# Group norm and channel attention: ScalarE's passes and copies in another order, one value pass given to VectorE

## The edit

ScalarE's steady order in the outputs takes `x4` ahead of the products `p` and `h3` behind them, and `x8` is appended there. In the slots the first three copies stand without a pass between them, and then `h6`, `h7`, `h8` stand behind each second copy, and the exponential behind the eighth copy. GpSimd does subtraction 5 ahead of the norms' power. VectorE does two of its four early statistics pieces ahead of `spread` (a multiply of the scores, L831) instead of behind it. In the first round `x2` moves from ScalarE to VectorE (`v2`, behind the copy `z`), and GpSimd's third subtraction waits for VectorE accordingly.

```diff
-ACT_A = {0: ["h6"], 1: ["h7"], 3: ["x8"], 4: ["h8"], 6: ["exp"], 11: ["v"], 14: ["m"]}
-ACT_B = ["x0", "x1", "x2", "h0", "h1", "t2", "t0", "t1", "h2", "x3", "h3", "p", "x4", "h4", "x5", "h5", "x6", "x7"]
-POOL_B = ["power", 0, 1, 2, 3, 4, "norms", 5, 6, 7, 8]
+ACT_A = {2: ["h6"], 4: ["h7"], 6: ["h8"], 7: ["exp"], 11: ["v"], 14: ["m"]}
+ACT_B = ["x0", "x1", "x2", "h0", "h1", "t2", "t0", "t1", "h2", "x3", "x4", "p", "h3", "h4", "x5", "h5", "x6", "x7", "x8"]
+POOL_B = ["power", 0, 1, 2, 3, 4, 5, "norms", 6, 7, 8]
-VEC_B = {..., 17: ["spread", "bn", "bn", "bn", "bn"]}
+VEC_B = {..., 17: ["bn", "bn", "spread", "bn", "bn"]}
-FIRST_ACT_B = ["h0", "h1", "x2", "h2", "t2", "t0", "t1", "x3", "p", "h3", "x4", "h4", "x5"]
+FIRST_ACT_B = ["h0", "h1", "h2", "t2", "t0", "t1", "x3", "p", "h3", "x4", "h4", "x5"]
-FIRST_VEC_B = {0: ["var", "gram", "wm", "v0", "v1", "z", "t2", "t0"],
+FIRST_VEC_B = {0: ["var", "gram", "wm", "v0", "v1", "z", "v2", "t2", "t0"],
-BY_VECTOR_1 = 2
+BY_VECTOR_1 = 3
-                        elif what in ("v0", "v1"):
+                        elif what in ("v0", "v1", "v2"):
                             second_value(int(what[1]))
```

More of the change, by code:

```diff
@@ L70 @@
 PE_B = {0: ["gram"], 1: ["sums"], "in 4": ["w0"], "in 7": ["w1"], 11: ["scores"], 13: ["squares"]}
-ACT_A = {0: ["h6"], 1: ["h7"], 3: ["x8"], 4: ["h8"], 6: ["exp"], 11: ["v"], 14: ["m"]}
-ACT_B = ["x0", "x1", "x2", "h0", "h1", "t2", "t0", "t1", "h2", "x3", "h3", "p", "x4", "h4", "x5", "h5", "x6", "x7"]
-POOL_B = ["power", 0, 1, 2, 3, 4, "norms", 5, 6, 7, 8]
+ACT_A = {2: ["h6"], 4: ["h7"], 6: ["h8"], 7: ["exp"], 11: ["v"], 14: ["m"]}
+ACT_B = ["x0", "x1", "x2", "h0", "h1", "t2", "t0", "t1", "h2", "x3", "x4", "p", "h3", "h4", "x5", "h5", "x6", "x7", "x8"]
+POOL_B = ["power", 0, 1, 2, 3, 4, 5, "norms", 6, 7, 8]
 VEC_A = {0: ["soft_in"], 3: ["soft_out"], 7: ["v"], 11: ["m0"], 13: ["m1"], 17: ["stats"]}
-VEC_B = {0: ["gram"], 1: ["var"], 3: ["z"], 5: ["t2"], 7: ["t0", "t1"], 10: ["lo"], 13: ["norms"], 17: ["spread", "bn", "bn", "bn", "bn"]}
+VEC_B = {0: ["gram"], 1: ["var"], 3: ["z"], 5: ["t2"], 7: ["t0", "t1"], 10: ["lo"], 13: ["norms"], 17: ["bn", "bn", "spread", "bn", "bn"]}
 FIRST_PE_A = {17: ["sums"]}
```

## The computation

```python
# x: (16, 192, 48, 48) f32, 8 heads, d = 24, n = 2304
g = group_norm(x, 32 groups, eps 1e-5)          # no weights
qkv = tokens(g) @ w_qkv                         # (16, 2304, 576)
q, k, v = split(qkv)
q = q / max(norm over n, 1e-12)
k = k / max(norm over n, 1e-12) * temperature
attn = softmax(k^T q)                           # (d x d) for each head
out = (v @ attn) @ w_out + b_out
return x + out
```

## Where the time went without the edit

| | before |
|---|---|
| time, median of 3 (lowest to highest) | 363.25 us (363.08 to 363.44) |
| the profiled execution: time, span | 362.67 us, 360.9 us |
| busy: TensorE, VectorE, ScalarE, GpSimd | 88%, 79%, 67%, 40% |
| mean of one slot copy (L610) | 481 ns |
| mean of one value pass (L563), one high pass (L572) | 1027 ns, 1028 ns |
| mean of one subtraction on GpSimd (L500) | 1645 ns |
| granted TensorE clock | 0.989 |

### Its profile

How to read it: one execution, slowest core, us unless ns; L and a number is a source line. 1 busy time by engine, 2 the same in 40 slices (tenths; PEclk the granted TensorE clock), 3 DMA queues, 4 the chain that set the end, 5 groups by cost and what they waited for, 6 DMA issues and landing times.

```text
span 360.9 us, 9414 instructions
## 1 busy us (share of the span) xinstructions
PE 316.2 (88%) x3724; PEld 222.7 (62%) x3724; DVE 283.7 (79%) x703; ACT 240.3 (67%) x432; POOL 145.6 (40%) x129
## 2 busy tenths in 40 slices
PE   0149858999999999999999999999899999999895
PEld 0037645765678656866677656866677567856552
DVE  5899865895989698976989598977989585269874
ACT  1188499747987589748986689748975789640300
POOL 0069669205750178115840378017820576002000
PEclk9999979999999999999999999999999999999999
DMA  7999900005993298716992499627980565014976
GB/s 224 366 310 247 260 25 3 2 36 165 293 331 100 96 285 269 271 53 185 311 314 63 133 289 318 181 89 198 299 318 22 160 195 173 3 46 138 292 225 220
DMA packets 30828, 67.75 MB, mean 188 GB/s; under 512 B 5504, under 2 KB 12096, under 8 KB 30784
## 3 DMA queue, kind: packets, MB, share of 16 engines
q1 hardware_dynamic: 30544, 66.56, 59.6%
q10 hardware_dynamic: 240, 0.59, 0.6%
HBM read 29.38 MB, written 28.31 MB: 160 GB/s over the span
## 4 chain that ended last, share of the span: by engine, by line
issue 27%; PE 24%; ACT 20%; DVE 20%; POOL 5%; DMA 2%; SPq 0%; ACTq 0%; POOLq 0%; DVEq 0%
PE u_ps L1003 12%; ACT h_sb L572 8%; ACT xn L563 7%; DVE x_sb L926 6%; PE g_ps L1003 4%; DVE bnst L787 4%; PE s_ps L1003 4%; ACT tok L610 3%; POOL l_sb L500 3%; DVE pw L919 2%; POOL grs L506 2%; DMA x_sb<-in_x_dram 2%; DVE tq L903 1%; ACT tq L655 1%; DVE g_ps L912 1%
## 5 line engine op out<-in xcount | busy, mean ns | idle before, releaser
L500 POOL TENSOR_TENSOR l_sb<-xn,h_sb 128x768 f16<-128x768 f32 x63 | 102.7, 1645 | 48.5 <-ACT h_sb L572 48.5
L926 DVE SCALAR_TENSOR_TENSOR x_sb<-u_ps,bias,x_sb 128x384 f32<-128x384 f32 x144 | 84.1, 612 | 16.9 <-PE u_ps L1003 16.2
L1003 PE MATMUL g_ps<-tok 128*128 128x64 f16 (+1 forms) x864 | 86.0, 239 | 7.1 <-ACT tok L610 6.9
L610 ACT COPY tok<-u_ps 128x384 f32<-128x384 f32 x144 | 66.7, 481 | 19.9 <-PE u_ps L1057 18.1
L1003 PEld LDWEIGHTS g_ps<-tok 128*128 128x128 f16 x864 | 56.0, 98 | 33.3 <-ACT tok L610 11.9
L563 ACT ACTIVATE xn<-x_sb,rb 128x768 f32<-128x768 f32 x61 | 60.9, 1027 | 21.7 <-POOL rb L512 21.7
L1003 PE MATMUL u_ps<-h_sb,ml 128*128 128x384 f16 (+1 forms) x336 | 72.7, 326 | 0.0
L787 DVE BATCH_NORM_STATS2 bnst<-x_sb 128x6 f32<-128x384 f32 x144 | 69.9, 543 | 3.0 <-DMA x_sb<-in_x_dram 2.9
L572 ACT ACTIVATE h_sb<-x_sb,rb 128x768 f16<-128x768 f32 x63 | 64.1, 1028 | 8.4 <-PE u_ps L1003 6.8
L1054 PE MATMUL u_ps<-id,h_sb 128*128 128x128 f16 x288 | 49.1, 224 | 6.3 <-DVE l_sb L767 5.4
L506 POOL TENSOR_TENSOR grs<-gvar,minus_half 128x3 f32<-128x3 f32 x8 | 7.1, 882 | 107.0 <-DVE gvar L820 107.0
(11 more groups left out here) (149 smaller groups left out, 525.5 us busy)
## 6 DMA issues: line engine op xcount, KB each, us to landing
x_sb<-in_x_dram SPq DMA_DIRECT2D x48, 384.0 KB, 5.5
out_dram<-x_sb SPq DMA_DIRECT2D x48, 384.0 KB, 3.2
out_dram<-x_sb SPq DMA_DIRECT2D x48, 192.0 KB, 3.1
x_sb<-in_x_dram SPq DMA_DIRECT2D x45, 192.0 KB, 4.4
hl<-h_sb SPq DMA_DIRECT2D x48, 96.0 KB, 3.3
hl<-l_sb SPq DMA_DIRECT2D x48, 96.0 KB, 3.1
x_sb<-in_x_dram ACTq DMA_DIRECT2D x3, 192.0 KB, 4.4
w<-in_L_conv_w_qkv_dram SPq DMA_DIRECT2D x1, 288.0 KB, 7.7
```

What stands on the lines that cost most here:

```text
L500: nc.gpsimd.tensor_tensor(l_sb[:, par, t, cols], xn[:, c % XN_RING, :], h_sb[:, par, t, cols], ALU.subtract).then_inc(l_ok, 1)
L610: nc.scalar.copy(tok[:, j % TOK_RING, :, :].rearrange("p b n -> p (b n)").bitcast(F32), slot_words(j)).then_inc(tok_a, 1)
L926: V.scalar_tensor_tensor(out=xs, in0=block_ps(n), scalar=bias[:, t:t + 1], in1=xs, op0=ALU.add, op1=ALU.add).then_inc(out_ok, 1)
L1003: return nc.tensor.matmul(dst, lhs, rhs, start=start, stop=stop, skip_group_check=True)
```

## Timing with the edit

New time over old: 0.9979, so close to no change.

The changed kernel takes 362.55 us (median of 18 executions, 361.75 to 363.48) against 363.25 us (median of 18, 362.39 to 364.14): a ratio of 0.9979, interval 0.9970 to 0.9988. The profiled execution took 361.86 us with a span of 360.1 us; the span before was 360.9 us.

A forecast was written before the change was run, and what follows sets the result against it. TensorE, busy 88% of the span, was taken to bound the kernel through its waits. The sum was 363.25 - 0.9 (first round) + 0.2 (steady pairs) = 362.5 us, rounded to 362.4 us, range 360.6 to 363.8.

The forecast's parts named there:

- The first round gives about 0.9 us, once, and nothing later gives it back: First round: moving ScalarE's third value pass into VectorE's wait takes about 0.9 us off the path, once, and lastingly.
- ScalarE ran there without a pause: First round: ScalarE ran without a pause from the third value pass (1.01 us, 0.92 to the next instruction) through the copies.
- VectorE has room for the pass in its wait of 2.48 us: First round: VectorE waited 2.48 us for the first slot copy, and the moved value pass goes into that wait.
- case for the other side: Flip's hold and later exponential cost 0.3 us in six pairs, slowed moved pass gives nothing: 364.9 us; slower had chance 0.15.
- The copies give back at most 0.7 us a pair, 4.2 us in all: Steady pairs: TensorE's slot-copy waits, 0.7 us a pair, are all the new order can return, 4.2 us over six; little lasts.
- The flip is held by some 0.4 us: Steady pair: two statistics pieces ahead of the scores' multiply end it near 140.0 us, holding TensorE some 0.4 us.
- The value product's slack of 0.12 us is used up, and the exponential eats the rest: Steady pair: operand slack is 0.12 us; exponential behind the eighth copy starts about 144.75, so value product starts within 0.1 us of before.
- The fifth and the ninth value pass fit into ScalarE's idle time and cost nothing: Steady pair: these two value passes fit into ScalarE's idle time before the slots, at no cost.
- Steady pairs lose 0 to 0.1 us each, 0.2 us in all: Steady pairs: the new order was to cost 0 to +0.1 us each, +0.2 us in all.

## Review

### Why the prediction was right, and the terms that missed

The main cause of the measured 0.2% is the one value pass that moved from ScalarE to VectorE in the first round. With that part alone the kernel took 361.94 us against 362.79 us before, a ratio of 0.9977, while the change as a whole has 0.9979. All that was done to the steady pairs, alone, gave 1.0006 (0.9995 to 1.0018), which is nothing that can be measured.

In the steady pairs three effects of the new order nearly cancel: TensorE no longer waits for slot copies (worth about 1.3 us a pair), but it waits for the flip's operand (0.43 us) and for the value product's (0.98 us). "The flip" is TensorE's transpose of the scores (L1180), "the value product" its first matmuls on the softmax result `ax` (L1003).

- **The first round gives about 0.9 us, once, and nothing later gives it back.** The gain held: 0.85 us between the two medians above. In the traces it is cleaner from ScalarE's first high pass on, as that pass started at 44.90 us in one and 45.00 us in the other. The first slot copy followed it by 10.78 us before and by 9.86 us in the changed kernel, 0.92 us less. At the first value product 0.75 us of this were left (67.59 - 44.90 = 22.69 us against 68.44 - 45.00 = 23.44), so something was given back inside the first round; the last section says what is known of it.
- **ScalarE ran there without a pause.** It did not quite: ahead of two of its casts of `pw` (L662) it stood for 0.16 and 0.38 us, waiting for VectorE. These waits are still there after the change (0.15 and 0.38 us), since VectorE's steps hang on ScalarE's earlier cast of `tq` and moved up with it. So the whole chain moved by the length of one pass, from its start to that of the next instruction (0.91 us in the trace; the prediction has 0.92).
- **VectorE has room for the pass in its wait of 2.48 us.** It held, with nothing to spare. The pass took 1.74 us, where its two neighbours took 0.68 us each, and ended at 48.09 us; the next operation's operand had come at 47.97 us, and that operation started 0.04 us later (0.03 us before the change). The prediction named this slowing only in its case for the other side, where it was to cost the whole gain. The slowing came and cost nothing, as the wait was long enough.
- **The copies give back at most 0.7 us a pair, 4.2 us in all.** The waits went away as forecast, but this term was mis-sized. It was read from the matmuls' waits; the weight loads waited 0.21 + 0.52 + 0.52 = 1.25 us for copies in the same pair. With the exponential moved one place earlier in the changed kernel, a steady pair took 38.98 us against 39.88 in the kernel before, 0.90 us less, and that with the flip still held. With the 0.43 us of that hold added, the copies, with whatever else the steady tables move, are worth 1.33 us a pair (an estimate from these pair lengths). That kernel is 4.8 us faster than the changed one, more than the ceiling of 4.2, while the changed steady pairs by themselves had gained nothing (1.0006). The forecast survived because its sum did not use this term: whatever the copies give, TensorE then waits at the value product.
- **The flip is held by some 0.4 us.** It held, in five pairs. TensorE's matmuls wait 0.24 us, its weight loads 0.41 us, and with one statistics piece less ahead of the scores' multiply each steady pair became 0.43 us shorter and the kernel 2.1 us faster than the changed one.
- **The value product's slack of 0.12 us is used up, and the exponential eats the rest.** It held, and it is the larger part. The exponential starts 143.91 - 137.52 = 6.39 us behind the first copy instead of 144.57 - 138.30 = 6.27, so it did not move up when TensorE did; on the old times this is 144.69 us, for which the prediction has about 144.75 without showing its working. TensorE reached the value product and waited 0.79 us for its operand in each of six pairs. With the exponential set behind the seventh copy that wait was gone, a steady pair took 38.98 us instead of 39.96, and the kernel took 357.15 us, a ratio of 0.9846. The exponential's input had been ready at 142.32 us in the changed kernel, 1.59 us before it started.
- **The fifth and the ninth value pass fit into ScalarE's idle time and cost nothing.** It held for the ninth, as far as the trace shows: it ended at 137.47 us, the first slot copy started at 137.52. That is 0.78 us ahead of before, as much as TensorE was ahead in the last output matmuls (136.55 against 137.33 us). No run moves either pass alone.
- **Steady pairs lose 0 to 0.1 us each, 0.2 us in all.** The size per pair held (0.08 us); the total was off. The seventh pair has no statistics pieces of a later pair, so its flip is not held, and it returned 0.36 us. In all, the steady part cost 0.85 - 0.81 = 0.04 us in the traces instead of 0.2.

So both terms of the sum were somewhat too large, 0.9 us for 0.75 in the traces and 0.2 us for 0.04, and their errors offset each other: 0.75 - 0.04 = 0.71 us, where the medians differ by 0.70. That the forecast came within 0.15 us is in part luck; its mechanism, the first round as the whole gain and steady pairs that cancel, is what the runs show.

The prediction's case for the other side is mis-added: 0.3 us in each of six pairs and no gain from the moved pass make 363.25 + 1.8 = 365.05 us, not 364.9.

The Trainium skill bears on two of these. SBUF — State Buffer, "SBUF: two separate sides", says that VectorE's two-port operations and GpSimd share one pair of ports under an exclusive lock, so that one waits until the other's whole instruction is over. The trace agrees in kind: GpSimd's subtraction ran from 46.00 to 47.67 us, and the pass issued at 46.35 us ended 0.42 us after that; then GpSimd's next subtraction took 1.95 us instead of 1.63. But 0.42 us is less than the 0.68 us that the pass takes alone, so the rows do not show that it stood still for all of the subtraction. TensorE: Matmul & The Clock Gate, "Step-by-step: what each phase is for", says that weight loads can be pulled ahead of matmuls that are still running. The trace agrees by what is lost when an operand is late, as the weight load then waits longer than the matmul: a matmul wait of 0.79 us stood beside a weight-load wait of 0.96 us and was worth 0.98 us a pair, one of 0.24 us beside 0.41 us was worth 0.43 us, and the copies' 0.7 us beside 1.25 us were worth about 1.33 us.

### What to carry to other kernels

When waits for one thing are removed, look at the slack of the next operand on the same in-order engine before counting the gain: here a slack of 0.12 us stood behind a promised gain of 0.7 us a pair, and the new order moved the copies up but not the exponential that feeds that operand (6.27 us behind the first copy's start before, 6.39 us after). A short operation at the head of a long dependent chain (here 0.25 us of exponential, 2.5 us of VectorE steps behind it, then TensorE) belongs in the order at the moment that its input is ready, ahead of a 1 us pass that nobody waits for yet. To size such a gain on TensorE, read the waits of the weight loads beside those of the matmuls: in the steady pair the matmuls waited 0.7 us for copies and the weight loads 1.25 us, and about 1.33 us could be won. A pass taken off the chain that the slots wait for pays nearly its own length (0.92 us of 1.01), but only as often as that stretch occurs, once in this program.

### What the runs showed of the hardware that was not expected

- A value pass (128x768, f32 in SBUF) took VectorE 0.68 us in front, with GpSimd idle for all but the last 0.2 us of two such passes, and 1.74 us when it came 0.35 us into a GpSimd subtraction; GpSimd's following subtraction took 1.95 us instead of 1.63 us.
- The granted clock of TensorE stayed at its lower level longer in the changed kernel. Busy time in two stretches of the first round, of the kernel before (stretch, length, busy us of TensorE, its weight loads, VectorE, ScalarE, GpSimd with instruction counts, granted clock, DMA share, GB/s):

```profile
50.00:55.00 5.00, 3.85 (x60) 3.86 (x61) 4.50 (x10) 4.46 (x8) 2.76 (x3) 0.50 0.00 0
55.00:60.00 5.00, 3.73 (x45) 2.55 (x42) 2.54 (x6) 5.00 (x8) 4.92 (x4) 0.91 0.01 3
```

The same of the changed kernel:

```profile
50.00:55.00 5.00, 4.73 (x66) 4.46 (x66) 4.11 (x9) 4.62 (x7) 4.01 (x3) 0.50 0.02 3
55.00:60.00 5.00, 4.72 (x45) 3.59 (x45) 1.94 (x4) 5.00 (x9) 4.92 (x5) 0.59 0.00 0
```

A clock of 0.50 is the lower of the two levels (1.2 of 2.4 GHz). Before, in 45 to 50 us, TensorE had been busy for only 1.99 us, and for 1.88 us in the changed kernel. From the end of the fourth copy to the first flip TensorE took 60.22 - 59.10 = 1.12 us instead of 60.96 - 60.12 = 0.84 us, and the lead was 0.74 us at the flip after 1.02 us at the copies.

The clock there differs between traces with the same first round. In 55 to 60 us, the three further traces with the moved pass have 0.60 (the first round's part alone), 0.83 (the exponential one place earlier) and 0.65 (one statistics piece less ahead of the scores' multiply); the steady tables alone, without the moved pass, have 1.00. The second stretch of the kernel with the exponential one place earlier:

```profile
55.00:60.00 5.00, 3.91 (x47) 2.73 (x46) 1.94 (x4) 5.00 (x9) 4.92 (x5) 0.83 0.00 0
```

Counted from ScalarE's first high pass, the first slot copy is 0.91 to 0.92 us ahead of before in all four traces with the moved pass. The first value product is 0.75 and 0.78 us ahead in the two whose clock was 0.59 and 0.60, and 0.92 and 0.93 us ahead in the other two, in which the pass's gain arrives whole; of these one has 0.83, and the one with 0.65 had 0.66 instead of 0.50 in the stretch before. So the two traces in which some 0.15 us of the gain was given back are those of the four with the lowest clock over the two stretches together. That the moved pass itself keeps the clock low is not shown, as four traces with it and two without are few and the four differ among themselves.
